# Turning three sets of tiles by DMA in an attention and experts kernel

## What was changed

Three kinds of steps no longer run on TensorE and ScalarE but as transposing DMAs that SyncE issues: the stacks (`k`, 16 DMAs of 128 x 1536 fp16 into one joint tensor `STACKS` of which `QS` and `KS` are views), the rows of maxima (`t`, 16 DMAs of 128 x 512 fp16; the source is now a full-width tile `MPW`, zeroed once, of which eight columns in each block are used) and the hidden layer (`w`, 16 DMAs of 128 x 512 bf16). The placing of the rows by four small DMAs becomes a step of its own on SyncE (`u`). TensorE's list loses 48 steps and ScalarE's 48; SyncE's grows from 35 to 83. The three PSUM banks of `FILLED_S` serve only turned, scores and flat tiles. All waits that named the removed steps now name the DMAs' semaphores. The order of the steps that stay is written anew on all engines. The fp16 identity is no longer made.

```diff
     SP=(
-        "tttttttttccttctttyyyyyyttyyyyyyyyyy"),
+        "kkkkkktutkkuttuututkutkkuktuttkkkkucuccttuutwuwwwwtuyyyywwywtwuwyyyytuwwwwywywyyyyy"),
...
-FILLED_S = dict(turned=1, stacks=2, rows_turned=1, scores=1, hidden=1, flat=1)
+FILLED_S = dict(turned=1, scores=1, flat=1)
...
+        STACKS = sb("STACKS", [P, SLABS // PILE, TOKENS], F16)
+        QS, KS = STACKS[:, 0:QH // PILE, :], STACKS[:, QH // PILE:SLABS // PILE, :]
+        MPW = sb("MPW", [P, 2, CQ, P], F16)
+        MP = MPW[:, :, :, 0:2 * GRP].rearrange("p s i (h c a) -> p s i h c a", h=PILE, c=2)
+        MT = sb("MT", [P, 2, CQ, P], F16)
...
             for kind, n in steps_of("SP"):
-                if kind == "rows_turned":
+                if kind == "stacks":
+                    sp.wait_ge(low, n + 1)
+                    sp.dma_start_transpose(STACKS[:, :, n * P:(n + 1) * P], TS[:, n % 2].rearrange("p s b d -> p (s b d)")
+                                           ).then_inc(stacked[n % 2], 16)
+                elif kind == "rows_turned":
+                    sp.wait_ge(m_parts, n + 1)
+
+                    after(sp, m_rows[n % 2], n // 2 * 64)
+                    sp.dma_start_transpose(MT[:, n % 2], MPW[:, n % 2].rearrange("p i n -> p (i n)")).then_inc(m_turned[n % 2], 16)
+                elif kind == "hidden":
+                    sp.wait_ge(gated, n + 1)
+
+                    after(sp, y_ps, n - HELD + 1)
+                    sp.dma_start_transpose(HT[:, n % HELD], HB[:, n % 2]).then_inc(h_turned[n % 2], 16)
+                elif kind == "rows_placed":
                     b, c, grp = JOBS[n]
 
-                    sp.wait_ge(mt_sb, n + 1)
+                    sp.wait_ge(m_turned[n % 2], 16 * (n // 2 + 1))
...
                     if n == 0:
-                        sp.wait_ge(ts_ps, TILES)
+                        for parity in range(2):
+                            sp.wait_ge(stacked[parity], 16 * (TILES // 2))
...
-                    after(pool, mt_ps, n - 1)
+                    after(pool, m_turned[n % 2], 16 * (n // 2))
...
-                    after(pool, h_ps, n - 1)
+                    after(pool, h_turned[n % 2], 16 * (n // 2))
...
-                    after(act, ts_ps, n - 1)
+                    after(act, stacked[n % 2], 16 * (n // 2))
...
-                elif kind == "stacks":
-                    tile = slice(n * P, (n + 1) * P)
-
-                    act.wait_ge(ts_ps, n + 1)
-                    a.copy(KS[:, :, tile], bank(step).bitcast(F16)[:, 0:KVH * P].rearrange("p (g n) -> p g n", n=P)).then_inc(ks_sb, 1)
-                    a.copy(QS[:, :, tile], bank(step, 1).bitcast(F16).rearrange("p (g n) -> p g n", n=P)).then_inc(qs_sb, 1)
...
-                    pe.wait_ge(qs_sb, b * QT + max(part[1] for part in parts) + 1)
+                    tiles = b * QT + max(part[1] for part in parts) + 1
+                    pe.wait_ge(stacked[0], 16 * ((tiles + 1) // 2))
+                    after(pe, stacked[1], 16 * (tiles // 2))
...
-                    pe.wait_ge(h_sb, n + 1)
+                    pe.wait_ge(h_turned[n % 2], 16 * (n // 2 + 1))
```

More of the change, by code:

```diff
@@ L117 @@
[L117 to L125 removed]
+        "pxxPjjxxjjxxxjjxjjmmmmmmmmmmmmmmssmssmssmmssvmssxmssmssmsssmvmssmsvsmsmssvmsssmvsmssmvsssmsmvssmssms"
@@ L135 @@
 )
 KINDS = dict(W="largest", p="range", P="scales", n="moments", z="norm", x="turned", j="project", l="parts", k="stacks", m="maxima", M="rows",
-             t="rows_turned", s="scores", v="product", r="untwisted", b="quotients", g="rank", G="weigh", c="cast", e="experts",
+             t="rows_turned", u="rows_placed", s="scores", v="product", r="untwisted", b="quotients", g="rank", G="weigh", c="cast", e="experts",
              E="factors", w="hidden", a="flat", y="output")
@@ L265, in build @@
         (gstep, gdiff, gexp) = map(sem, ("gstep", "gdiff", "gexp"))
-        (up_ps, tanhed, silu, f_ps, hidden, gated, h_ps, h_sb, y_ps, y_ready, y_out) = map(
-            sem, ("up_ps", "tanhed", "silu", "f_ps", "hidden", "gated", "h_ps", "h_sb", "y_ps", "y_ready", "y_out"))
+        (up_ps, tanhed, silu, f_ps, hidden, gated, y_ps, y_ready, y_out) = map(
+            sem, ("up_ps", "tanhed", "silu", "f_ps", "hidden", "gated", "y_ps", "y_ready", "y_out"))
         def after(eng, s, count):
@@ L280, in build @@
         o_bank = ps[:, 7, :]
-        READ_OUT = dict(turned=xt_sb, project=v_taken, maxima=m_max, rows_turned=mt_sb, scores=s_exp, untwisted=o_norm,
-                        experts=silu, factors=hidden, hidden=h_sb, flat=a_sb, output=y_ready)
+        READ_OUT = dict(turned=xt_sb, project=v_taken, maxima=m_max, scores=s_exp, untwisted=o_norm,
+                        experts=silu, factors=hidden, flat=a_sb, output=y_ready)
         def bank_free(step, at=0):
@@ L289, in bank_free @@
                 return
[L290 to L294, removed]
+            (kind, n), _ = before
+            nc.tensor.wait_ge(READ_OUT[kind], n + 1)
         block = ctx.enter_context(nc.Block())
@@ L314, in _ @@
                             sp.dma_start(QS[row:row + 1, pairs, tokens],
-                                         MT[2 * (PILE * h + part):2 * (PILE * h + part) + 2, n % 2, :]).then_inc(m_rows[n % 2], 16)
+                                         MT[2 * (PILE * h + part):2 * (PILE * h + part) + 2, n % 2].rearrange("a i n -> a (i n)")).then_inc(m_rows[n % 2], 16)
                 elif kind == "cast":
@@ L334, in _ @@
             g.memset(HIDE[:], 0.0).then_inc(zeroed, 1)
-            g.memset(IDH[:], 0.0).then_inc(zeroed, 1)
+            g.memset(MPW[:], 0.0).then_inc(zeroed, 1)
             g.memset(NHALF[:], -0.5).then_inc(zeroed, 1)
             pool.wait_ge(zeroed, 5)
-            for t in (IDF, IDB, IDH):
+            for t in (IDF, IDB):
                 g.affine_select(out=t[:], in_=t[:], compare_op=ALU.not_equal, fill=1.0, base=0,
@@ L504, in _ @@
                     a.copy(AT[:, n % 2], bank(step)[:, 0:D].rearrange("p (k n) -> p k n", k=KT)).then_inc(a_sb, 1)
[L505 to L510, removed]
         @block.vector
@@ L630, in _ @@
                     dve.wait_ge(v_taken, TILES)
-                    dve.wait_ge(made, 6 + E)
+                    dve.wait_ge(made, 5 + E)
                     best(RS, TOP0, HOT0)
@@ L663, in _ @@
             t_ = nc.tensor
-            pe.wait_ge(made, 4)
+            pe.wait_ge(made, 3)
             for kind, n in steps_of("PE"):
@@ L675, in _ @@
                     pe.wait_ge(w_all, 1)
-                    pe.wait_ge(made, 5)
+                    pe.wait_ge(made, 4)
                     t_.matmul(o_bank[:, P:P + 1], ONE[:], LARGEST[:], start=True, stop=True).then_inc(w_wide, 1)
@@ L693, in _ @@
                     mm.then_inc(pj_ps, 1)
[L694 to L710, removed]
                 elif kind == "maxima":
@@ L755, in _ @@
                         if n == 0:
-                            pe.wait_ge(made, 6)
+                            pe.wait_ge(made, 5)
                         after(pe, o_taken, o)
@@ L780, in _ @@
                     mm.then_inc(up_ps if kind == "experts" else f_ps, 1)
[L781 to L785, removed]
-                        mm = t_.transpose(bank(step).bitcast(BF16)[:, k * P:(k + 1) * P], HB[:, n % 2, k * P:(k + 1) * P], IDB[:])
-                    mm.then_inc(h_ps, 1)
                 elif kind == "flat":
```

45 lines of the change are left out of this document (21 added, 24 removed).

## The computation

```python
x = x + attn(xn, wq, wk, wv, wo) + ffn(xn, router_w, w1, w2, w3)
# attn: 16 query heads and 4 key/value heads of 16 values, rotary positions, causal mask, softmax, then wo
attn = einsum('bhqd,bhkd->bhqk', rope(q), rope(k)) / sqrt(16)
out  = softmax(where(causal, attn, -inf)) @ v
# ffn: 8 experts of 64 hidden values, the best 2 of each token, weighed by a softmax of their two scores
h = silu(xb @ w1[e]) * (xb @ w3[e]);  y = (h @ w2[e]) * weight
```

## Baseline

| | |
|---|---|
| time, median of three runs | 320.28 us (319.95 to 320.36) |
| the profiled execution: time, span | 320.21 us, 318.3 us |
| TensorE (PE) busy | 292.7 us, 92% of the span |
| ScalarE (ACT) busy | 262.9 us, 83% |
| VectorE (DVE) busy | 242.7 us, 76% |
| GpSimd (POOL) busy | 125.8 us, 40% |
| DMA, all queues | 7.15 MB, 22 GB/s on average |

### Its profile

How to read it: one execution, slowest core, us unless ns; L and a number is a source line. 1 busy time by engine, 2 the same in 40 slices (tenths; PEclk the granted TensorE clock), 3 DMA queues, 4 the chain that set the end, 5 groups by cost and what they waited for, 6 DMA issues and landing times.

```text
span 318.3 us, 7291 instructions
## 1 busy us (share of the span) xinstructions
PE 292.7 (92%) x2554; PEld 129.0 (41%) x2563; DVE 242.7 (76%) x362; ACT 262.9 (83%) x514; POOL 125.8 (40%) x254
## 2 busy tenths in 40 slices
PE   0889779899999998999999899999999999999996
PEld 0555433344433342344343434445534434343345
DVE  3789999999878878688559799986789885941232
ACT  1178588898999999998999999887869799999961
POOL 6384724555455263532433274353213122224220
PEclk9999999999999999999999999999999999999999
DMA  7300000000000000000000420000020000010002
GB/s 248 115 0 4 1 3 3 1 3 3 2 2 1 3 2 2 0 3 3 0 4 2 134 68 1 4 1 2 2 83 3 16 4 0 2 55 15 16 2 82
DMA packets 6531, 7.15 MB, mean 22 GB/s; under 512 B 609, under 2 KB 5985, under 8 KB 6497
## 3 DMA queue, kind: packets, MB, share of 16 engines
q1 hardware_dynamic: 5808, 5.90, 5.8%
q10 hardware_dynamic: 688, 0.79, 0.7%
HBM read 4.46 MB, written 2.10 MB: 21 GB/s over the span
## 4 chain that ended last, share of the span: by engine, by line
PE 77%; DVE 11%; ACT 6%; issue 3%; DMA 2%; SPq 0%; ACTq 0%; DVEq 0%
PE ps L760 22%; PE ps L742 15%; PE ps L727 10%; DVE PM L602 8%; PE ps L692 6%; PE ps L807 4%; PE ps L779 4%; PE ps L720 4%; ACT PR L479 4%; PE ps L805 3%; PE ps L769 2%; PE ps L701 2%; DMA X<-x 2%; PE ps L683 2%; PE ps L794 2%
## 5 line engine op out<-in xcount | busy, mean ns | idle before, releaser
L479 ACT ACTIVATE PR<-ps,SCALE 128x512 f32<-128x512 f32 (+1 forms) x320 | 184.7, 655 | 17.4 <-PE ps L742 16.1
L602 DVE TENSOR_REDUCE PM<-ps 128x8 f32<-128x1024 f32 x144 | 169.6, 1220 | 17.0 <-PE ps L727 15.7
L760 PE MATMUL ps<-PR,VA 128*32 128x512 f32 (+3 forms) x768 | 78.7, 496 | 0.5 <-ACT OA L486 0.2
L742 PE MATMUL ps<-QS,KS 64*128 64x512 f16 (+3 forms) x384 | 72.5, 328 | 2.6 <-ACT PR L479 2.1
L405 POOL TENSOR_SCALAR_AFFINE_SELECT PR<-PR 128x512 f32<-128x512 f32 x64 | 40.0, 638 | 84.6 <-ACT PR L479 84.5
L727 PE MATMUL ps<-KS,QS 64*128 64x128 f16 (+2 forms) x640 | 59.3, 261 | 5.1 <-DVE PM L602 5.0
L742 PEld LDWEIGHTS ps<-QS,KS 64*128 64x128 f16 x384 | 23.2, 93 | 55.5 <-ACT PR L479 34.1
L727 PEld LDWEIGHTS ps<-KS,QS 64*128 64x128 f16 x640 | 23.7, 94 | 41.7 <-issue 38.4
L760 PEld LDWEIGHTS ps<-PR,VA 128*32 128x32 f32 x768 | 17.0, 108 | 25.1 <-issue 19.5
L692 PE MATMUL ps<-WP,XT 128*128 128x392 f32 x64 | 26.6, 548 | 0.0
L420 POOL TENSOR_TENSOR HB<-MIXED,GATE 128x512 bf16<-128x512 f32 x16 | 16.6, 1044 | 24.1 <-DVE MIXED L655 23.4
(11 more groups left out here) (93 smaller groups left out, 297.8 us busy)
## 6 DMA issues: line engine op xcount, KB each, us to landing
X<-x SPq DMA_DIRECT2D x8, 256.0 KB, 6.3
out<-X SPq DMA_DIRECT2D x16, 128.0 KB, 1.8
MIXED<-w SPq DMA_DIRECT2D x3, 512.0 KB, 3.9
QS<-MT SPq DMA_DIRECT2D x64, 2.0 KB
WP<-w_proj ACTq DMA_DIRECT2D x1, 392.0 KB, 4.3
WO<-wo ACTq DMA_DIRECT2D x1, 256.0 KB, 5.9
CS<-tables ACTq DMA_DIRECT2D x1, 128.0 KB, 4.9
```

Of the source, the lines that this page charges most:

```text
L479: a.activation(PR[:, k % RING, j, 0:width], bank(step)[:, 0:width], ACT.Exp, scale=SCALE[:]).then_inc(s_exp, 1)
L602: v_.tensor_reduce(spots, two_banks(step).rearrange("p h (a s n) -> p h a s n", a=2, n=P), AX.X, ALU.max).then_inc(m_max, 1)
L742: mm = t_.matmul(bank(step)[:, at:at + width], KS[rows, grp, (b * QT + kb) * P:(b * QT + kb + 1) * P], QS[rows, grp * PAIRS_OF_HEADS + j / ...
L760: mm = t_.matmul(o_bank[VW * j:VW * (j + 1), CHUNK - width:CHUNK], VA[:, b * KVH + grp, kb, :], PR[:, n % RING, j, at:at + width], start=i ...
```

## A guess before measuring

It took VectorE's maxima as the bound until 80 us, then TensorE, with waits for ScalarE hidden in its busy time. 14.7 + 6 + 2 - 0.2 = 22.5 us off a 318.3 us span, plus 1.9 us outside, gave 298 us, range 286 to 316.

## Measured

Faster: a run takes 3.8% less time than it did.

The changed kernel takes 307.47 us (median of four runs, 307.04 to 309.2) against 320.12 us for the kernel before on the same chip: ratio 0.9617 [0.9578, 0.9657], 3.8% less; the medians differ by 12.65 us. The profiled execution took 307.04 us with a span of 305.1 us. The forecast was 298 us in a range of 286 to 316.

What follows compares the result with a forecast made beforehand.

Steps and rivals of the forecast that it cites:

- the lower end for a transposing DMA: New DMAs on SyncE: one issue each, landing like plain transfers, 3.2 us a stack and 1.8 us for four blocks.
- Rival B: Start: DMA blocks priced singly make the fourth stack late; 304 us at 0.3 us a block, 316 at 0.558; 19%.
- rival C: SyncE's queue: blocks run one after another, slower than before from 0.65 us a block, 325 us at 0.75; 14%.
- D: Rows to scores: rows land late, scores wait once per job, 16 x 1.4 us eats the gain, 320 us; 5%.
- I take ScalarE's, 14.7 us: 80 to 180 us: gain set by ScalarE's removed copies of seven stacks and six rows, 14.7 us off.
- TensorE's end (6.7): 80 to 180 us: the transposes of seven stacks and six rows leaving TensorE's queue, priced at 6.7 us, not taken.
- Rival A: Both long stretches, 80 to 278.1 us, shrink until VectorE is full, idle 4 us in each; 289 us; 12%.
- The 85.3 us of the prediction: 80 to 180 us: length left after 14.7 us off 100, with VectorE's 77.71 us of work not reached as bound.
- the start, "0.2": Start: tile 3's stack by DMA takes 3.2 us instead of 3.0, costing 0.2 us.
- two tiles behind: GpSimd's waits for a free buffer, now on a DMA, cost 0 while it lands within some 5 us.
- 180 us to the end, 6 + 2: 180 to 278.1 us: 6 us, the middle between ScalarE's 7.9 and TensorE's 4.6; from there to the end: 2 us.
- I put this at 0: Maxima to scores: turning rows by DMA takes 1.8 to 4 us instead of 1.7, hidden by the order's leads; 0.

Runs made afterwards that it cites:

- old_all: Kernel before with stacks, rows of maxima and hidden layers all turned by DMA, in the old order of steps: 321.82 us, ratio 1.0059.
- old_t: Kernel before, old order, with only the rows of maxima turned by DMA: 318.78 us, ratio 0.9968.
- warm: Changed kernel plus two or three unused matmuls behind each of the first 14 maxima steps: 305.89 us, 0.9567 of the kernel before.
- t_late: Changed kernel plus a spare, awaited four-block transposing DMA ahead of each job's turning of rows: 314.76 us, 0.9847 of the kernel before.
- old_k: Kernel before, old order, with only the stacks turned by DMA: 325.9 us, ratio 1.0189.

## Review

### Why the prediction was right, and where not

**Right: the sign, the range, the price of a DMA.** Taking the lower end for a transposing DMA decided the case: 3.8 and 2.4 us to landing against 3.2 and 1.8 us forecast. Rival B needed 0.3 us a block and got 0.175; rival C needed 0.65. The Trainium skill ("VectorE: DVE Perf Modes", The three transpose paths) has 1309 ns for a block by DMA; as a price that adds up, twelve blocks would be estimated at 15.7 us, and they took 3.8. D, an eaten gain, did not come in the kernel as it stands, where the leads held for all jobs but one. The range held in part by luck: its upper end was rival B's, dear DMAs in the start, and what brought the time up to 307 us was something else.

**The profile it named.** ScalarE "near 219 us" measured 225.6, TensorE "near 270" 273.7, landings "of 2 to 4 us" 2.4 and 3.8 (at most 5.9), first scores "at 44 to 50 us" 48.01, VectorE "over 80%" 79%. ScalarE's 44.0 us of copies were summed from durations, but its busy time fell by 37.3 us: rows of one engine overlap (all of ScalarE's rows before sum to 310.6 us, its busy time is 262.9), and a sum of them is more than the time they hold it.

**Too large: 80 to 180 us, "I take ScalarE's, 14.7 us".** The table shows 6 to 9 us there, near TensorE's end (6.7) and far from ScalarE's. The reason given was wrong: that TensorE's 97% hides waits for ScalarE's copies. `old_all` takes the same copies away, and the loads' waits for exponentials stay at 16.6 us. TensorE's own matmuls filled the stretch, before (97.61 of 100 us) and after (97.00), so the prices of the transposes that left its list are what there was to win, and only once the list is laid out so that no other wait takes their place. This reading fits the numbers but has no run of its own. VectorE did 119 instructions instead of 106, which is more than the pace alone: the new order also takes maxima earlier (the eightieth, at 150 us, is 8.7 us ahead of before; the 130th exponential, at 149 us, 5.3 us). Rival A's bound is not reached: VectorE is idle for 10.9 us where that rival leaves it 4. The 85.3 us of the prediction is the length that it left the stretch, so it had VectorE busy for 91% of it, and 89% was measured.

**Too small: the start, "0.2".** It compared one stack's way (3.0 us against 3.2) at the fourth tile, where it took 4.0 us, from 26.89 to 30.88 us. On the chain is the landing of the second stack:

```profile
19.71 5.00 DMA STACKS<-MIXED
...
31.93 4.63 DVE PM L597 x4
```

It took 5.0 us, issued while the first was still under way, and ScalarE waits for it before it may overwrite `TS` with the fourth tile's parts:

```profile
24.80 0.62 ACT L467 CAST MIXED<-MIXED 128x512 f16<-128x512 f32 x1 [1.30 <-DMA STACKS<-MIXED]
```

That is a wait "two tiles behind", which the forecast cost at 0 for GpSimd and did not name for ScalarE. The first maximum ends 0.8 us later than before. It may be nearer 2 us, an estimate: ahead of all stacks, the first eight matmuls of the projections take 3.90 us in this trace and 5.15 us in that of before, and 3.85 us in `old_t`, which has TensorE's list of before up to there. The loss grows to 3.5 us at the nineteenth maximum, mostly by the clock (2.2 us by `warm`). "The prediction is wrong … if TensorE's clock falls below 1.00 in waits that weren't there" came true in its first half: it fell, in gaps that were there before and that transposes had filled. The text asked for no price for it. By 80 us most of the loss has been made up, where the forecast had neither loss nor gain.

**A little too large: 180 us to the end, 6 + 2.** The table and the count give 6 to 7 us; TensorE's ends there are 4.6 + 2.3 = 6.9. Here the middle of both ends was taken for the first part, and it held better than ScalarE's end above.

**"I put this at 0": rows to scores; waits on DMA two tiles behind.** Right for the rows as the kernel stands (one stall of 0.9 us, and removing it brought nothing that the times show), but close: `t_late` shows that a landing more would cost 7 us. The waits two tiles behind cost ScalarE 1.8 us, in the start as told above, and GpSimd 1.6 us, once.

So the gain is 13.2 us of span against 14.7 + 8 - 0.2 = 22.5. The middle, where ScalarE's end was taken for TensorE's, has 6 to 9 us of the miss; the start and the end have 1 to 2 us each. TensorE's three ends alone, 6.7 + 4.6 + 2.3, come to 13.6.

### What to carry to other kernels

Where every engine runs a fixed list, work taken off an engine is not time: it becomes time when the lists are laid out for what is left, so forecast the two together. Price it on the engine whose own work fills the stretch, and tell waits of the weight loads, beside which matmuls run, from waits of the matmuls. A step moved away from TensorE in a stretch where it mostly waits can cost its clock, and the price lands on work that wasn't touched. Moving a step to DMA trades busy time for latency: give the leads, start included, one full landing with its queueing, and ask what a second would cost.

### What the runs showed of the hardware

- A transposing DMA of twelve 128 x 128 blocks of 2 bytes issues in 1.44 us and lands in 3.8 us; one of four blocks in 1.20 and 2.4 us (medians). In the start they come in pairs, and the second of a pair took up to 1.95 us to issue and 5.9 us to land.
- TensorE's granted clock fell from 1.00 to 0.50, from 37.2 to 54.2 us, after two stretches in which it was busy 0.72 and 1.38 of 2 us, and stayed at 1.00 where it had been busy 0.99 and 1.79; extra matmuls without use kept it at 1.00 there.
- A short fall shows in the time: of 18 executions of the kernel before, timed beside `old_k`, the six with a mean clock of 0.995 took 320.56 to 320.98 us and the twelve at 1.000 took 318.7 to 320.33 us, 1.6 us between the medians.
- The profile's rows of one engine can sum to more than its busy time: taking 44.0 us of ScalarE's copies away freed 37.3 us.
